# Weight preparation in its own program block, or spread over the first period of an attention kernel

**Profiler page.** How to read it: one execution, slowest core, us unless ns; L and a number is a source line. 1 busy time by engine, 2 the same in 40 slices (tenths; PEclk the granted TensorE clock), 3 DMA queues, 4 the chain that set the end, 5 groups by cost and what they waited for, 6 DMA issues and landing times.

```text
span 2826.9 us, 60063 instructions
## 1 busy us (share of the span) xinstructions
PE 2591.7 (92%) x24704; PEld 1599.8 (57%) x24704; DVE 1841.0 (65%) x3446; ACT 1835.5 (65%) x2576; POOL 1237.3 (44%) x894
## 2 busy tenths in 40 slices
PE   8486789999999999999999999999999999999798
PEld 5353445565645665466655665466655656457446
DVE  4258767676676767676676756777676766766524
ACT  1176778666785668766686667866676667866341
POOL 0350576226651556326652356425662266514330
PEclk7599899999999999999999999999999999999999
DMA  5278897798877887788977899687977889768703
GB/s 187 68 137 162 176 186 146 150 161 169 176 148 130 178 176 157 135 160 174 179 146 135 166 174 177 134 153 154 193 143 151 160 169 179 147 110 157 175 16 76
DMA packets 1328514, 429.05 MB, mean 152 GB/s; under 512 B 1252337, under 2 KB 1301617, under 8 KB 1324785
## 3 DMA queue, kind: packets, MB, share of 16 engines
q1 hardware_dynamic: 1328240, 425.22, 76.1%
HBM read 100.06 MB, written 23.07 MB: 44 GB/s over the span
## 4 chain that ended last, share of the span: by engine, by line
PE 69%; DVE 13%; DMA 5%; ACT 3%; issue 3%; POOL 2%; SPq 0%; ACTq 0%
PE work L786 41%; PE work L863 10%; PE scores L815 9%; PE scores L786 8%; DVE small L1048 5%; DMA probs_t<-probs_hl 5%; DVE probs_hl L1070 3%; ACT probs L961 1%; DVE work L1107 1%; ACT probs_hl L975 1%; PE work L837 1%; DVE small L1053 1%; POOL probs_hl L1230 1%; DVE gn_stats L1130 1%; DVE x_z L1111 1%
## 5 line engine op out<-in xcount | busy, mean ns | idle before, releaser
L961 ACT ACTIVATE probs<-scores,small 128x1024 f32<-128x1024 f32 x576 | 689.1, 1196 | 551.8 <-DVE small L1053 550.7
L1048 DVE TENSOR_REDUCE small<-scores 128x1 f32<-128x1024 f32 x576 | 700.7, 1217 | 481.9 <-PE scores L815 284.7
L1235 POOL TENSOR_TENSOR nat<-staging,nat 128x512 f16<-128x512 f32 x192 | 270.3, 1408 | 685.0 <-ACT nat L995 684.7
L1230 POOL TENSOR_TENSOR probs_hl<-probs,probs_hl 128x1024 f16<-128x1024 f32 x256 | 543.4, 2130 | 54.6 <-ACT probs_hl L975 53.9
L1070 DVE SCALAR_TENSOR_TENSOR probs_hl<-probs,small,probs_hl 128x1024 f16<-128x1024 f32 x320 | 447.3, 1398 | 16.5 <-ACT probs_hl L975 16.5
L786 PE MATMUL work<-z,wqkv_pair 128*128 128x512 f16 x1536 | 373.1, 398 | 64.2 <-POOL z L1266 28.5
L815 PE MATMUL scores<-nat 64*128 64x512 f16 x3072 | 382.0, 382 | 40.8 <-ACT probs L961 40.3
L863 PE MATMUL work<-probs_t,nat 128*64 128x256 f16 x6144 | 368.2, 277 | 49.7 <-DMA probs_t<-probs_hl 49.6
L863 PEld LDWEIGHTS work<-probs_t,nat 128*64 128x64 f16 x6144 | 339.3, 112 | 76.8 <-issue 47.7
L975 ACT ACTIVATE probs_hl<-probs,small 128x1024 f16<-128x1024 f32 x320 | 363.5, 1137 | 11.6 <-DVE small L1066 11.6
L786 PE MATMUL work<-probs_t,att_u 128*128 128x128 f16 x6144 | 353.8, 219 | 13.2 <-ACT staging L992 7.4
(11 more groups left out here) (120 smaller groups left out, 2559.0 us busy)
## 6 DMA issues: line engine op xcount, KB each, us to landing
wide<-w_wide SPq DMA_DIRECT2D x23, 1024.0 KB, 6.0
wide<-x SPq DMA_DIRECT2D x21, 1024.0 KB, 6.0
wqkv_pair<-w_pairs SPq DMA_DIRECT2D x32, 512.0 KB, 4.6
y<-x_z SPq DMA_DIRECT2D x32, 512.0 KB, 4.8
probs_t<-probs_hl SPq DMA_TRANSPOSE x576, 4.5
wqkv_pair<-w_pairs SPq DMA_DIRECT2D x32, 256.0 KB, 3.9
z_staging<-x SPq DMA_DIRECT2D x32, 256.0 KB, 3.9
att_u<-x SPq DMA_DIRECT2D x16, 512.0 KB, 4.8
```

The source lines that it names most:

```text
L961: nc.scalar.activation(probs32[k % P32_SLOTS], scores[:, k % BANKS0, :, :].rearrange("p a t -> p (a t)"), ACT.Exp, bias=exp_bias[:, k % BA ...
L1048: v.tensor_reduce(neg_max[:, k % BANKS0:k % BANKS0 + 1], scores[:, k % BANKS0, :, :], AX.XY, ALU.max, negate=True).then_inc(neg_max_done, 1)
L1230: g.tensor_tensor(probs_lo[k % BOTH_SLOTS], probs32[k % P32_SLOTS], probs_hi[k % BOTH_SLOTS], ALU.subtract).then_inc(lo_by_gpsimd, 1)
L1235: g.tensor_tensor(split_home(piece, 1), stg[:, STAGE_NO[piece] % 2, :], split_home(piece, 0), ALU.subtract).then_inc(split_done, 1)
```

**Old kernel.**

| what | before |
|---|---|
| median of 3 runs | 2829.59 us (2823.95 to 2829.79) |
| profiled execution, its own time | 2828.69 us |
| its span in the profile | 2826.9 us |
| PE busy (matmul) | 2591.7 us, 92% of the span |
| DVE, ACT, POOL busy | 1841.0, 1835.5, 1237.3 us |
| mean granted clock of PE | 0.964 of full speed |
| last DMA issued by the first block (`w_wide`) | from 100.84 us |
| first DMA issued by the second block (`wqkv_pair`) | 110.18 us |

**Computes.**

```python
# layer 0
xn = group_norm(x, norm_w, norm_b)                       # 32 groups, eps 1e-5
q, k, v = split(qkv_w @ xn + qkv_b)                      # 8 heads of 64
a = softmax(q k / sqrt(64)) v
x = x + proj_w @ a + proj_b
# layer 1
hn = group_norm(x, gn_gamma, gn_beta)                    # eps 1e-6
q, k, v = q_w @ hn + q_b, k_w @ hn + k_b, v_w @ hn + v_b
x = x + proj_w @ (softmax(q k / sqrt(512)) v) + proj_b
```

**Change tried.** The first block and the barrier behind it are gone. In the one block that is left:

- SP loads the qkv weights in four chunks, each with a semaphore, then the input of batch 0. ACT issues the loads of the other weights, once the last chunk has landed (q, k) and once the input has (v, proj of both layers).
- Period -1 holds the qkv bias sums, scales and splits of the qkv weights (hi now written by ACT straight from f32, lo by one DVE instruction), and the product M. The weights of the first pair of heads go from SBUF to their tile; all pairs still go to DRAM for later.
- Period 0 holds the product U (pieces `uprod`, slots 35, 40, 45, 50), three sets of bias sums (pieces `bsum`, slots 8, 30, 55) and the scaling and splitting of the projection's, M's and U's weights.
- The second four z chunks of batch 0 are made in the slots of the first four.

```diff
+Z0_FIRST = {53: (0, 1), 54: (2, 3), 55: (4, 5), 56: (6, 7)}
...
+UPROD_AT, BSUM_AT = (35, 40, 45, 50), (8, 30, 55)
+for _c, _s in enumerate(UPROD_AT):
+    GROUPS_AT[(0, _s)].append(("uprod", 0, _c))
+for _i, _s in enumerate(BSUM_AT):
+    GROUPS_AT[(0, _s)].append(("bsum", 0, _i))
+WP_TOP, WP_FACTOR, WP_HI, WP_STORE = 9, 11, 12, 19
+M_GAIN, U_GAIN, MU_TOP, MU_FACTOR, MU_HI, MU_STORE = 31, 57, 61, 62, 63, 72
...
-        with nc.Block() as block:
-            @block.sync
-            def _(sp):
...
-                load_weights(wq1, "q1", loaded_qk)
-                load_weights(wk1, "k1", loaded_qk)
...
-                load_weights(w0t, "qkv_t", loaded_w0)
...
-                pe.wait_ge(loaded_qk, 2 * 16)
-                product(wq1, wk1, range(CT))
...
-                product(wv1, wp1t, range(CT, 2 * CT))
...
+                def load_first():
+
+                    for c in range(CT):
+                        sp.dma_start(w0t[:, c, :], w["qkv_t"].rearrange("(j p) c -> p j c", p=P)[:, c, :])\
+                          .then_inc(loaded_w0[c], DMA_INC)
...
+                    for h in (1, 0):
+                        sp.dma_start(xin_v[:, h], of_batch(x, 0)[:, :, cols_of(h)]).then_inc(x_loaded[h], DMA_INC)
+
+                def pass_weights():
+
+                    sp.wait_ge(w0_split, CT)
+                    for s in range(2):
+                        for n in range(2):
+                            sp.dma_start(w_qk[:, s, :, n, :], w0s[s][:, :, n, 0, :]).then_inc(first_pair, DMA_INC)
+                        sp.dma_start(w_v[:, s], w0s[s][:, :, 2, 0, :]).then_inc(first_pair, DMA_INC)
+                    for p in (1, 2, 3, 0):
+                        for s in range(2):
+                            half = scratch[p, :, s * 1536:s * 1536 + 1536]
+                            sp.dma_start(half.rearrange("p (c n o) -> p c n o", c=CT, n=3),
+                                         w0s[s][:, :, :, p, :]).then_inc(w0_stored, DMA_INC)
...
+                def weight_product(out, a_nat, b_v, c):
+                    for k in range(CT):
+                        last = nc.tensor.matmul(out, a_nat[:, k, c * P:c * P + P], b_v[:, k, :],
+                                                start=(k == 0), stop=(k == CT - 1))
+                    return last
...
+                def bsum_piece(piece):
+
+                    _, b, i = piece
+                    pairs = ([(wp0t, b_qkv[:, 2 * CT:3 * CT])], [(m_raw, shift1), (wk1, bq1)], [(u_raw, shift1), (wp1t, bv1)])[i]
...
+                    for o in range(CT):
+                        for k, (a, v) in enumerate(pairs):
+                            for c in range(CT):
+                                last = nc.tensor.matmul(bank(piece)[:, o:o + 1], a[:, c, o * P:o * P + P], v[:, c:c + 1],
+                                                        start=(k + c == 0), stop=(k == len(pairs) - 1 and c == CT - 1))
...
+                def bias_sums_qkv():
+
+                    pe.wait_ge(loadedv, 2 * DMA_INC)
+                    for c in range(CT):
+                        pe.wait_ge(loaded_w0[c], DMA_INC)
+                        for o in range(3 * CT):
+                            last = nc.tensor.matmul(first_sums[:, o:o + 1], w0t[:, c, o * P:o * P + P], shift0[:, c:c + 1],
+                                                    start=(c + o == 0), stop=(c == CT - 1 and o == 3 * CT - 1))
+                    last.then_inc(bias_sums0, 1)
...
+                bias_sums_qkv()
                 for b, s in ALL_SLOTS:
+                    if (b, s) == (-1, 53):
+                        product_m()
...
+                    if (b, s) == (-1, 52):
+                        act.wait_ge(factor0_ready, 1)
+                        for c in range(CT):
+                            scaled_hi(w0s[0][:, c].rearrange("p n j o -> p (n j o)"), w0t[:, c, :], tmp[:, 12 + c:13 + c], w0_hi)
...
+                def lo_qkv(c):
+                    hi, lo = (w0s[k][:, c].rearrange("p n j o -> p (n j o)") for k in range(2))
+                    dve.wait_ge(w0_hi, c + 1)
+                    v.scalar_tensor_tensor(lo, w0t[:, c, :], tmp[:, 12 + c:13 + c], hi, ALU.mult, ALU.subtract)\
+                     .then_inc(w0_split, 1)
...
+                def prepare_first(s):
+                    if s == 43:
+                        bias_qkv()
+                    if s == 50:
+                        factors_qkv()
+                    if 53 <= s < 53 + CT:
+                        lo_qkv(s - 53)
```

More of the change, by code:

```diff
@@ L100, with z0_at @@
 ALL_SLOTS = [(b, s) for b in PERIODS for s in range(SLOTS)]
+def z0_at(b):
+    return Z0_FIRST if b == -1 else Z0_AT
 def has_l0(b):
@@ L194 @@
 RESID_NO = numbers("proj")
-EVAC_NO = numbers("pv0", "pv1", "gn")
+EVAC_NO = numbers("pv0", "pv1", "gn", "bsum")
+UPROD_NO = numbers("uprod")
 PV0_NO = numbers("pv0")
@@ L329, in build @@
         gavg = cst[:, P:2 * P]
[L332 to L338, removed]
+        w0t = ringbuf[:, 0:6144].rearrange("p (c o) -> p c o", c=CT)
+        wp0t = aubuf[:, 6144:8192].rearrange("p (c o) -> p c o", c=CT)
+        wq1, wk1, wv1, wp1t = (xzbuf[:, 2048 * i:2048 * i + 2048].rearrange("p (j c) -> p j c", j=CT) for i in range(4))
+        m_raw, u_raw = (xgbuf[:, 2048 * i:2048 * i + 2048].rearrange("p (c o) -> p c o", c=CT) for i in range(2))
+        gain_row = aubuf[:, 4096:4096 + C]
         w0s = [f16(aubuf[:, 3072 * s:3072 * s + 3072]).rearrange("p (c n j o) -> p c n j o", c=CT, n=3, j=PAIRS)
                for s in range(2)]
[L341 to L344, removed]
+        wp0_v = f16(ringbuf[:, 6144:8192]).rearrange("p (s c o) -> p s c o", s=2, c=CT)
+        wm1_v, wu1_v = (f16(xzbuf[:, 4096 + 2048 * i:6144 + 2048 * i]).rearrange("p (s c o) -> p s c o", s=2, c=CT)
+                        for i in range(2))
         gain0, shift0 = vec[:, 0:4], vec[:, 4:8]
@@ L373, in build @@
         work = ctx.enter_context(nc.psum_tensor("work", [P, 2, HALF], F32))
-        proj, pv = work[:, 0, :], work[:, 1, :]
+        m_banks = [scores[:, c // 2, c % 2, :] for c in range(CT)]
+        first_sums = scores[:, 2, 0, 0:3 * CT]
         loaded_qk, loaded_vp, loadedv = sem("loaded_qk"), sem("loaded_vp"), sem("loadedv")
[L378 to L381, removed]
@@ new lines, in build @@
+        loaded_w0 = [sem(f"loaded_w0_{c}") for c in range(CT)]
+        loaded_wp0, loaded_gain = sem("loaded_wp0"), sem("loaded_gain")
+        x_loaded = [sem(f"x_loaded_{h}") for h in range(2)]
+        bias_sums0, bias0_ready, b_cur_ready = sem("bias_sums0"), sem("bias0_ready"), sem("b_cur_ready")
+        tops_in, tops_out, setup_chain = sem("tops_in"), sem("tops_out"), sem("setup_chain")
+        factor0_ready, factor_p_ready, factor1_ready = sem("factor0_ready"), sem("factor_p_ready"), sem("factor1_ready")
@@ L595, in build @@
+        w0_hi, w0_split, w0_stored = sem("w0_hi"), sem("w0_split"), sem("w0_stored")
+        first_pair = sem("first_pair")
+        wp_hi, wp_split, mu_hi, mu_split = sem("wp_hi"), sem("wp_split"), sem("mu_hi"), sem("mu_split")
+        m_filled, m_kept, u_kept = sem("m_filled"), sem("m_kept"), sem("u_kept")
+        wp_stored, mu_stored = sem("wp_stored"), sem("mu_stored")
         y_stored = [sem(f"y_stored_{h}") for h in range(2)]
@@ new lines, in pass_wide @@
+                def pass_wide(b, s):
+                    if (b, s) == (0, 0):
+                        sp.wait_ge(w0_stored, 3 * PAIRS * DMA_INC)
+                        sp.dma_start(gain_row, w["gain1"].rearrange("(a n) -> a n", a=1).broadcast_to([P, C]))\
+                          .then_inc(loaded_gain, DMA_INC)
+                    if (b, s) == (0, WP_STORE):
+                        sp.wait_ge(wp_split, CT)
+                        sp.dma_start(scratch_wide[2], wp0_v.rearrange("p s c o -> p (s c o)")).then_inc(wp_stored, DMA_INC)
+                    if (b, s) == later(0, MU_STORE):
+                        sp.wait_ge(mu_split, 2 * CT)
+                        for i, split in enumerate((wm1_v, wu1_v)):
+                            sp.dma_start(scratch_wide[i], split.rearrange("p s c o -> p (s c o)")).then_inc(mu_stored, DMA_INC)
@@ L705, in weights_after @@
                     if j == 3:
+                        if f == 1:
+                            sp.wait_ge(w0_stored, 3 * PAIRS * DMA_INC)
                         sp.wait_ge(staged, STAGE_NO[piece] + 1)
@@ L761, in _ @@
                     if s == WP_LOAD and has_l0(b):
+                        if b == 0:
+                            sp.wait_ge(wp_stored, DMA_INC)
                         if has_next(b):
@@ L797, in bank_free @@
                             pe.wait_ge(resid_done, RESID_NO[before] + 1)
+                        elif before in UPROD_NO:
+                            pe.wait_ge(u_kept, UPROD_NO[before] + 1)
                         else:
@@ L809, in scores0 @@
                         pe.wait_ge(split_done, STAGE_NO[("qkv", b, p, 3)] + 1)
+                    if k == 0:
+                        pe.wait_ge(m_kept, CT)
```

(176 more changed lines are left out.)

193 lines of the change are left out of this document (19 added, 174 removed).

**After the run.** New time over old: 0.9898, so faster.

| what | before | after |
|---|---|---|
| median | 2829.69 us (4 runs) | 2799.48 us (2798.12 to 2801.64, 4 runs) |
| ratio to before | | 0.9898, 95% interval 0.9884 to 0.9912 |
| span of the profiled execution | 2826.9 us | 2798.4 us |
| mean granted clock of PE | 0.964 | 0.971 |
| first scores of layer 0 start at | 151.1 us | 68.9 us |

The kernel is 30.2 us faster, 1.0% by the ratio, and the interval is clear of 1. The first scores start 82.2 us earlier, so 52 us were given back on the way.

The account below looks back on a forecast made before the run. The prediction took one serial chain to bound the start and PE to bound the kernel later. From 2829.6 us it took 79 for earlier first scores and added 31 for PE and 6 for DVE and slow matmuls: about 2788 us, range 2764 to 2812.

Parts of the forecast that it names:

- The start: Before the first scores of layer 0: they were to come at about 72 us, not 151.1, which is 79 us earlier.
- the qkv bias sums: On PE at the start: 18.2 us of sums after the first weights land around 7 us, ending at about 26 us.
- the weight product: On PE before the first scores: at most 16.4 us, hidden behind DVE's splitting of the four weight chunks.
- six copies: Before the first scores: small copies into the weight tile, interleaved with about 12 us of scaling and splitting; no separate size.
- What PE pays in the first period: Deferred work on PE in the first period: some 48 us, of which 17 us absorbed and 31 us paid.
- the sums: 80 one-column sums on PE in the first period: 7.0 us for 16, 26 us for the rest, at clock 0.51.
- PE's idle time: First period: little buffering in the scores loop, so a 13 us block is absorbed only by idle time next to it.
- The 31 us charged to PE: First period: the part of PE's some 48 us of added work that was not absorbed and lengthens the kernel.
- The 6 us for DVE and slow-clock matmuls: First period: 6 us more for DVE, busy 57.5 of 71 us, and for matmuls at half clock after the sums.

**Why the prediction was right in direction, and too hopeful by 12 us.**

It gave 2788 us, 42 us under before; the kernel took 2799.5, 30 under, inside the range of 2764 to 2812. That it came so near is in part luck: it charged to PE what two stalls took that it did not have. Below, the lead is how much earlier than in the kernel before a unit's exponential starts; units are numbered from the first scores on, 64 in the first period.

**The main cause of the gain** is that PE's part of the one-head and bias preparation no longer stands ahead of the first scores. With product U and the three sets of bias sums put back there, in the same single program, they took PE 45 us, the first scores came at 111.6 us, not 68.9, and the kernel took 2828.2 us, against 2829.7 before and 2799.5 changed. Removing the barrier and reordering the start bought a lead of 39.5 us at the first scores in that variant and left nothing at the end (ratio to before 0.9995, 0.998 to 1.001): 24 of the 34.7 us that it lost by unit 80 went in the two stretches with the POOL stalls told below.

**The start**: predicted 79 us earlier, 72 us in place of 151; measured 82.2, at 68.9. Right in its parts: the qkv bias sums took 20.6 us and ended at 26.9 us (forecast 26), the weight product hid behind the splitting as said, and six copies cost PE a wait of 3.8 us.

**What PE pays in the first period**: predicted 48 us of work, 17 absorbed and 31 paid. This step failed. The work measured 37 us: product U 14.6 us, the sums 22.7 us rather than 33 (blocks of 3.9, 9.9 and 8.8 us, forecast 7, 13 and 13), since PE's clock was still high when these blocks began. The timeline of PE shows one block in the changed kernel:

```profile
193.94 1.05 PE L831 MATMUL work<-vectors,g 128*128 128x1 f32 x8
...
197.54 1.24 PE L831 MATMUL work<-vectors,g 128*128 128x1 f32 x8
198.64 1.84 PE L831 MATMUL work<-vectors,x_z 128*128 128x1 f32 x8
...
203.83 2.74 PE L677 MATMUL scores<-nat 64*128 64x512 f16 x12
```

Eight records, that is four one-column f32 matmuls, take 1.05 us at a granted clock of 0.96 (193.9 to 198.6 us) and 1.84 us at 0.50 (198.6 to 203.8 us), that is 2.4 and 1.2 GHz; the clock fell while PE did nothing but these, and the scores behind them took 2.74 us in place of 1.47. And most of the work was absorbed: with the two stalls below removed, leaving out 12 of the 16 matmuls of product U and 68 of the 80 of the sums (some 30 us, an estimate from the times above) changed the time by 3.4 us and the lead at unit 80 by 7.3. Leaving out most of the sums alone, with the stalls in place, gave no gain that can be measured (2801.4 us against 2799.5). The four pieces of product U, between units 33 and 46, cost nothing to be seen: the lead is 49.9 us at unit 32 and 50.8 at unit 48. The prediction took PE's idle time (it was busy 43.6 and 59.9 of 71 us in two stretches of the kernel before) as room only next to each block; the lead after the block above came back in part instead (53.3 us at unit 28, 46.7 at unit 30, 49.9 at unit 32).

**What the prediction did not have**: two stalls of other engines. First, SP waits for all stores of the weight pairs before it may load the second pair. The bias pairs' stores, of 4-byte runs, were put between the weights' stores, and PE stood 12.2 us. With them put behind, as in the kernel before, SP was past this wait at 76.7 us instead of 90.2, and the kernel took 2790.0 us. Second, two maxima over partitions on POOL stand in the first period, where POOL also makes the lo halves that PE waits for (the kernel before takes its two maxima in the first block); each stops POOL for 13 us. With plain copies in their place the kernel took 2788.5 us. With both it took 2770.6 us. So the two stalls are worth 26 us by the ratios (29 by the medians) of the 52 given back. The 31 us charged to PE were near the right size, but not PE's.

The 6 us for DVE and slow-clock matmuls can't be told apart from what is left. Without stalls and most of the PE work the lead still falls from 83.3 us at unit 0 to 66.3 at unit 80. Some 4 of these 17 us go between units 68 and 72, in every variant, just behind the store of M and U, which the change moved into SP's queue there; DVE's and ACT's deferred work is still in that kernel too. No run took the store or this work out, so which of them pays is argued, not shown.

**What to carry to other kernels.**

When preparation is moved from a serial start into the running pipeline, ask of every instruction, not only of the long ones, what it does to its engine: here a 0.4 us instruction stopped POOL for 13 us. Work for an engine that is 60 to 85% busy in a loop paced by others can be nearly free there: some 30 us of PE's cost 3 to 7. Ahead of the loop such work took its full length. Where an early wait covers a set of stores, keep tiny strided ones from between the large ones (12 us of PE here), and look at when the wait ends, not at the bytes.

**What the hardware showed that was not expected.**

- A maximum over partitions on POOL between ordinary POOL work: 0.37 to 0.38 us of its own, 5.9 to 6.0 us of idle time ahead and 7.0 to 7.3 us behind in the changed kernel, both times, gone when a copy takes its place. The Trainium skill, page "GPSIMD Engine Reference", section "2.1 Instruction dispatch", says that the first call to a freshly loaded kernel of that engine also pays a code load of about 6 us that no instruction in the profile stands for; the idle time ahead is of that size, but each of the two paid it, and that code was loaded there no run shows.
- Eight 384 KB weight stores and four 1 KB stores of 4-byte runs: issued in 16.7 us with the small ones last, in 29.6 us with them mixed in, where one small store took up to 7.4 us to issue. Why the large ones slow down beside the small ones no run here shows. The Trainium skill, page "DMA: Bandwidth & Descriptors", section "Rules for kernel authors", says that a transfer with a strided last dimension becomes one descriptor per element; the trace agrees. It has 1312 packets of 4 bytes in this stretch (47 to 92 us) and 1216 in that of the kernel before (55 to 82 us), where six DMAs fewer ran, so 16 belong to each DMA as such; without these, 1024 are left in both, 256 for each of the four stores of 1 KB. The weights' packets, of 256 bytes, took 18 ns in the mean with the small stores last and 47 ns with them mixed in (595 ns between 59 and 63 us). The changed kernel's view of DMA from 60 to 66 us in 40 slices (busy tenths, then GB/s) has engines busy at few GB/s in its first half, where the weight stores alone move some 215:

```profile
DMA  9099090990199690122982795628999999999999
GB/s 3 0 5 7 0 3 0 9 12 3 10 19 17 15 12 5 9 14 20 20 15 12 27 34 31 15 26 55 108 85 189 288 287 290 294 239 178 264 282 285
```

- In both orders SP's wait ended 4 to 5 us after the last bytes had moved: at 90.2 us with the last packet done at 84.9 in the changed kernel, at 76.7 with 72.5 when the small stores came last. Which store's completion came so late is open.
